# A graph network's adjacency stage: relation counts computed turned

### Which function is being tuned?

```python
def _L1_gnn_ref(H, edge_index, W):
    src, dst = (edge_index[0], edge_index[1])
    new_H = segment_sum(H[src], dst, num_segments=H.shape[0])
    return relu((H + new_H) @ W)
...
def _L3_gnn_ref(node_states, edge_index, edge_type_ids, W_self, b_self, W_msg, b_msg, rel_emb):
    rel_vec = rel_emb[clip(edge_type_ids, 0, 63)]
    msg = (node_states[src] + rel_vec) @ W_msg.T + b_msg
    agg = segment_sum(msg, dst, num_segments=n_nodes)
    agg = agg / maximum(deg, 1.0)[:, None]
    return node_states @ W_self.T + b_self + agg
```

### Which lines change?

The count matmul swaps its operands. The weights are now 128 columns that hold the second half of the source one-hots and the 64 relation one-hots, with a stride of 4 elements; the moved operand is the destination one-hots, 128 columns. The counts come out as relations by destinations, in partitions 64 to 127 of the bank; partitions 0 to 63 hold sums that nothing reads. The transposes and the first of ScalarE's two copies are gone, the remaining copy stands in step 2 of the next group, and the waits follow.

```diff
--- before.py
+++ after.py
@@ -296,7 +296,6 @@
         adjf = adjf_r[:, :].rearrange("p (r n) -> p r n", r=XBUF)
         identr = identr_r[:, :]
         crel = ring[:, 10240:10240 + 4 * 4 * P].bitcast(fp32).rearrange("p (r n) -> p r n", r=2)
-        crelT = XT[:, HC:HC + 2 * CT].rearrange("p (r n) -> p r n", r=2)
         adj3 = ring[:, 0:3 * ACH * 2 * P].bitcast(u8).rearrange("p (r n) -> p r n", r=3)
         crel3 = ring[:, 7680:7680 + 4 * 4 * P].bitcast(fp32).rearrange("p (r n) -> p r n", r=2)
 
@@ -545,8 +544,6 @@
         applied = sem("applied")
         acc = sem("acc")
         crel_cp = sem("crel_cp")
-        crel_tr = sem("crel_tr")
-        crelT_cp = sem("crelT_cp")
         crel_io = [sem(f"crel_io{n}") for n in range(2)]
         ag_ready = sem("ag_ready")
         post = sem("post")
@@ -790,7 +787,7 @@
             def rel_store(q):
                 w = even_width(q)
                 sp.wait_ge(crel_cp, q + 1)
-                sp.dma_start(crel_d[q][:, 0:w], crel[0:NREL, q % 2, 0:w]).then_inc(crel_io[q % 2], 16)
+                sp.dma_start(crel_d[q][:, 0:w], crel[P - NREL:P, q % 2, 0:w]).then_inc(crel_io[q % 2], 16)
 
             for n in range(BANKS * NCK):
                 q, c = n // NCK, n % NCK
@@ -1270,10 +1267,10 @@
 
             def rel_rows(q):
                 w = even_width(q)
-                act.wait_ge(crel_tr, q + 1)
+                act.wait_ge(rel_mm, (q + 1) * NB)
                 if q >= 2:
                     act.wait_ge(crel_io[q % 2], 16 * (q // 2))
-                C.copy(crel[0:NREL, q % 2, 0:w], bank(3 + q % 2)[0:NREL, 0:w]).then_inc(crel_cp, 1)
+                C.copy(crel[P - NREL:P, q % 2, 0:w], bank(5 + q % 2)[P - NREL:P, 0:w]).then_inc(crel_cp, 1)
 
             for q in range(BANKS):
                 w = even_width(q)
@@ -1289,10 +1286,8 @@
                         C.copy(adj_slot(s), adj_bank(s)[:, 0:w]).then_inc(adj_act, 1)
                     if q == 0 and b % 2 == 0 and HBANK - 1 + b // 2 < BANKS:
                         round_rows(1, HBANK - 1 + b // 2)
-                    if q and b == 9:
+                    if q and b == 2:
                         rel_rows(q - 1)
-                act.wait_ge(rel_mm, (q + 1) * NB)
-                C.copy(crelT[:, q % 2, 0:w // 2], bank(5 + q % 2)[:, 0:w // 2]).then_inc(crelT_cp, 1)
             rel_rows(BANKS - 1)
 
             normalise(2, X)
@@ -2523,7 +2518,7 @@
                 kind, K, past = min(L, 1), gen_own(L), gen_past(L)
                 if L == 1:
                     pe.wait_ge(ag_ready, BANKS)
-                    pe.wait_ge(crelT_cp, BANKS)
+                    pe.wait_ge(crel_cp, BANKS)
                     pe.wait_ge(rc_cp, 1)
                     for b in range(NB):
                         o = T.transpose(PS[:, b * P:(b + 1) * P], X[:, b, :], ident[:, :])
@@ -2556,8 +2551,8 @@
                 if b == 0:
                     pe.wait_ge(ohs_ready, q * JN + 2)
                     if q >= 2:
-                        pe.wait_ge(crelT_cp, q - 1)
-                    T.matmul(bank(5 + q % 2)[:, 0:even_width(q) // 2], zeros[0:1, 0:P], zeros[0:1, 0:even_width(q) // 2],
+                        pe.wait_ge(crel_cp, q - 1)
+                    T.matmul(bank(5 + q % 2)[:, 0:even_width(q)], zeros[0:1, 0:P], zeros[0:1, 0:even_width(q)],
                              start=True, stop=False, skip_group_check=True)
                 pe.wait_ge(ohs_ready, q * JN + b + 2)
                 if s == 3:
@@ -2572,7 +2567,7 @@
 
                 def hots(buf, to, d):
                     return (buf[:, 0:OH1].rearrange("p (n b) -> p n b", b=4)[:, :, d], to[:, d, :],
-                            buf[:, OH1:OH1 + CT].rearrange("p (n b) -> p n b", b=4)[:, :, d])
+                            buf[:, OH1 + CT - 4 * P:OH1 + CT].rearrange("p (n b) -> p n b", b=4)[:, :, d])
 
                 usual = (ohs[:, s % SBUF, :], hots_in[c % HBUF][:, :, b % ACH, :])
                 extra = (ohx[:, q % 2, :], hots_ex[:, q % 2, :, :])
@@ -2585,24 +2580,17 @@
                 o.then_inc(adj_mm, 1)
                 for d, blk in enumerate(both):
                     _, d1, r1 = hots(*usual, d)
-                    o = T.matmul(bank(5 + q % 2)[:, d * NREL:(d + 1) * NREL], d1, r1, start=False, stop=False, skip_group_check=True)
+                    o = T.matmul(bank(5 + q % 2)[:, d * P:(d + 1) * P], r1, d1, start=False, stop=False, skip_group_check=True)
                     if b == 0:
                         _, d1, r1 = hots(*extra, d)
-                        o = T.matmul(bank(5 + q % 2)[:, d * NREL:(d + 1) * NREL], d1, r1, start=False, stop=False, skip_group_check=True)
+                        o = T.matmul(bank(5 + q % 2)[:, d * P:(d + 1) * P], r1, d1, start=False, stop=False, skip_group_check=True)
                 o.then_inc(rel_mm, 1)
-
-            def rel_turned(q):
-                pe.wait_ge(crelT_cp, q + 1)
-                pe.wait_ge(ag_ready, q + 1)
-                for d in range(len(even(q))):
-                    o = T.transpose(bank(3 + q % 2)[0:NREL, d * P:(d + 1) * P], crelT[:, q % 2, d * NREL:(d + 1) * NREL], ident[:, :])
-                o.then_inc(crel_tr, 1)
 
             def apply1(s):
                 q, b = s // NB, s % NB
                 w = even_width(q)
                 if b == 0 and q >= 2:
-                    pe.wait_ge(crel_cp, q - 1)
+                    pe.wait_ge(ag_ready, q - 1)
                 if q == 0:
                     pe.wait_ge(xp_rest, b // 4 + 1)
                 pe.wait_ge(adjf_cp, s + 1)
@@ -2628,9 +2616,6 @@
                 for n in (s, s + 1):
                     if n < NS:
                         apply1(n)
-                        if n >= NB and n % NB == 7:
-                            rel_turned(n // NB - 1)
-            rel_turned(BANKS - 1)
             with pe.If(general == 1):
                 sums(1)
 
@@ -2653,11 +2638,10 @@
 
             def sums1_wait(i):
                 pe.wait_ge(ag_ready, (even_need(i) if i < 3 else BANKS))
-                if i == 3:
+                if i == 5:
                     pe.wait_ge(crel_cp, BANKS)
-                if i >= 5:
-                    pe.wait_ge(crelT_cp, BANKS)
                 if i == 0:
+                    act_copied(pe, NS - 1)
                     pe.wait_ge(rc_cp, 1)
 
             dense(post, sums1_wait, [(AG, W1[:, :])])
```

### What did one profiled run look like?

The page is one execution under the profiler, slowest core; times in us unless marked ns, Lnnn a source line. Parts: engine busy times, 40 slices in busy tenths (PEclk is TensorE's granted clock), DMA queues, the critical chain, the costliest instruction groups (busy, mean ns, idle before and its releaser), DMA issues.

```text
span 1088.0 us, 27899 instructions
## 1 busy us (share of the span) xinstructions
PE 1002.6 (92%) x10463; PEld 874.7 (80%) x10463; DVE 861.1 (79%) x1934; ACT 691.3 (64%) x1489; POOL 218.2 (20%) x260
## 2 busy tenths in 40 slices
PE   3798979699999999995999999779999999989997
PEld 3343557599999999995788889669999999976775
DVE  6875999988998989987766677788787888766754
ACT  3467765454555555456888888577677776776554
POOL 4501340000000000000000000126666666610000
PEclk9899999899999999997999999889999999999998
DMA  6000020366767677752866564235444445334232
GB/s 159 1 2 1 4 68 3 121 207 225 238 215 225 222 238 227 204 175 72 292 195 193 172 201 141 82 104 140 138 136 129 131 131 139 109 112 124 69 99 82
DMA packets 86925, 150.38 MB, mean 138 GB/s; under 512 B 14524, under 2 KB 58375, under 8 KB 86557
## 3 DMA queue, kind: packets, MB, share of 16 engines
q1 hardware_dynamic: 65609, 116.01, 35.9%
q10 hardware_dynamic: 16122, 22.16, 5.7%
q0 software_dynamic: 5056, 10.36, 3.9%
HBM read 112.56 MB, written 35.94 MB: 136 GB/s over the span
## 4 chain that ended last, share of the span: by engine, by line
PE 81%; DVE 10%; ACT 4%; issue 3%; DMA 2%; POOL 0%; POOLq 0%; DVEq 0%; SPq 0%; ACTq 0%
PE PS L2500 14%; PE PS L2705 14%; PE PS L2488 11%; PE PS L2688 8%; PE PS L2611 7%; PE PS L2791 6%; PE PS L2581 3%; PE PS L2588 3%; PE PS L2326 2%; PE PS L2339 2%; DVE ring L1659 2%; DVE vo L1663 2%; PE PS L2403 2%; ACT X L1227 1%; PE PS L2357 1%
## 5 line engine op out<-in xcount | busy, mean ns | idle before, releaser
L1151 ACT CAST vo<-XT 128x768 f32<-128x768 bf16 (+1 forms) x218 | 180.3, 827 | 163.7 <-PE PS L2705 64.2
L984 POOL DMA_INDIRECT XT<-tab,ring x158 | 159.9, 1012 | 113.5 <-PE PS L2705 60.2
L2500 PE MATMUL PS<-vo 128*128 128x133 f32 x1300 | 175.9, 284 | 1.2 <-ACT vo L1151 1.2
L2500 PEld LDWEIGHTS PS<-vo 128*128 128x128 f32 x1300 | 157.2, 191 | 1.4 <-issue 1.4
L2488 PE MATMUL PS<-kp,ring 128*128 128x132 bf16 x1950 | 146.7, 221 | 3.2 <-DVE ring L1631 1.7
L2705 PE MATMUL PS<-vo 128*128 128x128 f32 x984 | 132.8, 279 | 0.0
L2488 PEld LDWEIGHTS PS<-kp,ring 128*128 128x128 bf16 x1950 | 125.6, 97 | 5.4 <-DVE ring L1631 1.8
L1641 DVE TENSOR_TENSOR XT<-iotab,XT 128x768 bf16<-128x768 bf16 (+1 forms) x218 | 120.0, 551 | 3.2 <-DMA hots_d<-XT 1.5
L2705 PEld LDWEIGHTS PS<-vo 128*128 128x128 f32 x984 | 118.9, 191 | 3.0 <-issue 2.4
L2490 PE MATMUL PS<-SDP,ring 128*128 128x12 bf16 x650 | 110.2, 170 | 0.0
L1286 ACT CAST adjf_r<-PS 128x512 fp32r<-128x512 f32 (+1 forms) x175 | 92.4, 550 | 25.4 <-PE PS L2581 23.6
(11 more groups left out here) (350 smaller groups left out, 2008.6 us busy)
## 6 DMA issues: line engine op xcount, KB each, us to landing
ring<-rows_d SPq DMA_DIRECT2D x146, 416.0 KB, 5.8
hots_d<-XT ACTq DMA_DIRECT2D x108, 192.0 KB, 4.7
big<-hots_d SPq DMA_DIRECT2D x10, 640.0 KB, 5.3
XT<-hots_d SPq DMA_DIRECT2D x10, 640.0 KB, 4.8
adj_d<-ring SPq DMA_DIRECT2D x20, 320.0 KB, 2.4
big<-hots_d SPq DMA_DIRECT2D x8, 480.0 KB, 4.4
adj_d<-ring SPq DMA_DIRECT2D x15, 240.0 KB, 2.1
ring<-adj_d SPq DMA_DIRECT2D x11, 320.0 KB, 3.0
```

The source lines that it names most:

```text
L984: G.indirect_dma_start(far_rows[:, f % FBUF, :], None, tab[2], bass.IndirectOffsetOnAxis(ap=far_row[:, t:t + 1], axis=0)).then_inc(far_in[ ...
L1151: C.copy(ohd[:, k % 3, 0:n, :], ohb[:, k % 3, 0:n, :]).then_inc(hots_wide, 1)
L2500: T.matmul(bank(6 + b % 2)[:, 0:VW], ohd[:, k % 3, i, :], vals[:, k % 3, i, :], start=j == 0, stop=j == JN - 1).then_inc(scattered, 1)
```

### How long did it take before?

| what | value |
|---|---|
| median of the runs | 1088.47 us (1087.36 to 1089.75) |
| the profiled execution | 1089.84 us, its span 1088.0 us |
| TensorE busy, weight loads busy | 1002.6 us (92%), 874.7 us (80%) |
| VectorE, ScalarE, GpSimd busy | 861.1, 691.3, 218.2 us |
| adjacency stage | first adjacency matmul at 510.1 us, last at 678.7 us |
| in 610 to 635 us: TensorE, its weight loads, VectorE, ScalarE | 25.00, 21.68, 18.00, 20.63 us; granted clock 1.00 |
| chain of waits from 590 to 610 us | apply L2611 45.9%, adjacency L2581 22.8%, counts L2588 22.7%, L2618 4.2%, transposes L2598 2.2% (four at 603.8: 0.44 us) |

### What happened to the run time?

Run time stayed within half a per cent, down by 0.48%.

| what | before | after |
|---|---|---|
| median of 8 runs | 1089.45 us (1087.36 to 1091.51) | 1084.85 us (1082.58 to 1085.79) |
| span of the profiled execution | 1088.0 us | 1083.2 us |
| first adjacency matmul | 510.12 us | 510.42 us |
| first dense matmul of layer 1, behind the stage | 682.02 us | 676.86 us |
| from the one to the other | 171.90 us | 166.44 us |

The kernel became faster: the ratio is 0.9952 (95% interval 0.9940 to 0.9964), 4.6 us less. The forecast was 1091.0 us, 2.5 us more than the 1088.47 us known of the kernel before. The two profiles show that the difference arises between the first adjacency matmul and the first dense matmul: 5.5 us less there, 4.8 us less in the span.

What follows compares the result with a forecast made beforehand. The prediction took TensorE to bound the adjacency stage. Its terms, 5.5 + 0.8 + 0.3 - 2.4 - 1.1 = +3.1 us, less about half a microsecond for stalls, gave 1091.0 us, between 1086.5 and 1094.0.

Steps and rivals of the forecast that it cites:

- TensorE bounds the adjacency stage, and what it gains there reaches the end: Adjacency stage: TensorE busy for all of 25 us, alone in the chain of waits, so its gains or losses reach the end.
- The transposes lie on the path at 0.11 us each: Adjacency stage: 22 of the 25 removed transposes stand within it at 0.11 us each, saving 2.4 us.
- The dense matmuls behind the stage no longer wait for VectorE's copy: Stage's end: without the last three transposes the first dense groups start earlier, VectorE's next adds 1.1 us sooner.
- The opening matmul with twice the columns costs 0.3 us: Opening matmul of each of 7 groups clears twice the columns, adding 0.3 us in all.
- The turned count matmuls take the adjacency matmul's 60 ns instead of 53 ns: Adjacency stage: strided weights and 128 columns cost 7 to 10 ns more for each of 650 count matmuls, 4.5 to 6.5 us.
- up to 1.2 us more for the adjacency matmuls: Last adjacency matmul of each step, now followed by a strided load: at most 175 times 7 ns, 1.2 us.
- The strongest way to the other side: Adjacency stage: turned matmuls keep 53 to 58 ns, only the removals count, 1085.8 us; chance of faster 0.18.
- the alternation of loads: The opposing case's reason: count matmul pace belongs to loads alternating, not to their form, so 53 to 58 ns stays.
- the half microsecond of stalls at group changes: Group changes in the adjacency stage: about half a microsecond taken off the forecast sum for stalls.

### Why was the prediction wrong?

The main cause of the measured gain of 4.6 us is twofold. The removed transposes, with the wait they stood behind and less the wider opening matmul, gave 3.2 us of the adjacency stage. The turned count matmuls, forecast to cost about 6 us, gave 2.2 us, because the old ones moved columns with a stride, at half the rate. In the stage, TensorE needed 166.4 us where it had needed 171.9 us.

- TensorE bounds the adjacency stage, and what it gains there reaches the end: right. It was busy for all of 25 us before and after, and 5.5 us less in the stage became 4.8 us less in the span.
- The transposes lie on the path at 0.11 us each: right for the 22 inside the groups of destination blocks. With 18 of 25 left out of the kernel before, the stage was 1.7 us shorter and the time 2.6 us less (1.6 to 3.6); the 16 of them that stood inside groups gave 0.11 us each, which makes 2.4 us for the 22.
- The dense matmuls behind the stage no longer wait for VectorE's copy: right, with the size about right. From the start of the stage's last matmul to the first dense one it was 1.41 us and is now 0.11 us, so 1.3 us against the forecast 1.1 us. The wait put back alone made TensorE stand 0.65 us, the stage 0.8 us longer and VectorE's first add 0.86 us later (1.25 against 0.39 us behind its copy).
- The opening matmul with twice the columns costs 0.3 us: right in kind, too small. It took 0.08 to 0.11 us more in each of the six groups where it stands within the stage, 0.6 us.
- The turned count matmuls take the adjacency matmul's 60 ns instead of 53 ns, because strided weights are slow, 4.5 to 6.5 us and up to 1.2 us more for the adjacency matmuls: this is the step that failed, in size and in sign. The comparison that led to it (60 ns for four adjacency matmuls, 53 ns for four count matmuls, 55 ns for fifteen matmuls with contiguous weights in layer 2) laid the difference on the weights. It was read from the start of a group to the start of the next, and these starts mix two forms: read one by one inside a group, adjacency matmuls stood 56 ns apart and old count matmuls 60 ns, in the trace of the kernel before already. And contiguous weights in the turned product changed nothing: 1.981 us for two steps against 1.984 us, and 1084.86 us against 1084.85 us. The old count matmul was the slow one, by its moved operand: 64 contiguous columns in its place took 28 to 30 ns and brought the kernel to 1071.87 us, and 128 strided columns took 112 to 116 ns and brought it to 1119.43 us. Its 60 ns were the time of 64 columns at half rate and not a limit set by a load of weights. It also shifted some 20 ns from its own group of starts to the adjacency group behind it, which the reading booked as the slowness of the adjacency matmuls. The turned form takes 56 ns. With the old operands put back alone the stage took 168.7 us instead of 166.4 us.
- The strongest way to the other side was that the turned matmuls keep 53 to 58 ns, with 1085.8 us: at 56 ns this is what came to pass, and the time was 1084.85 us. The reason given for it, the alternation of loads, is not the one that the runs show, and that the number lies so near is in part luck. It holds no gain from the turned matmuls, which gave 2.2 us; its own terms make 1088.47 + 0.3 - 2.4 - 1.1 = 1085.3 us, not 1085.8; and the kernel before came to 1089.45 us in the comparison, 1 us more than was known.

With the terms as measured the sum of the stage is -2.2 (operands) - 2.4 (transposes inside the groups) - 1.3 (stage's end) + 0.6 (opening) = -5.3 us, against -5.5 us between the profiles. The 0.2 us left lie in the first group: with the old operands put back it was 0.16 us shorter than in the kernel before, and otherwise like kernels differ there by about 0.1 us. So nothing is left for the copies that moved on ScalarE, nor for the half microsecond of stalls at group changes which the forecast took off without a row.

The Trainium skill bears on two of these points. On TensorE: Matmul & The Clock Gate, section "Back-to-back issue gap", gives an isolated gap of 134 cycles for 128 columns and about 60 cycles for up to 64, which at 2.4 GHz are 56 and 25 ns; contiguous columns came to 55 to 56 ns and 28 to 30 ns here, so the trace agrees within a few ns. The 81 ns which the same section gives for 128 columns in a stream with weight loads does not show here; the measurement decides. The page SBUF — State Buffer of the Trainium skill, in its note on cachelines, holds that accesses run at full bandwidth with at least two hits in a line of 16 bytes, which a stride of 8 bytes gives. The moved operand of TensorE, at 55 against 26 ns for 64 more columns, did not run at full rate with that stride, so for this operand the measurement decides.

### What carries over to other kernels?

Before a pace is explained by weight loads, look at how the moved operand lies in memory: columns at a stride of 8 bytes took twice the time of contiguous ones, while strided weights cost nothing in the same stream, where matmuls of 56 ns cover their loads. When an operand has to be strided, make it the weights and move the contiguous one; if both can be contiguous, the shorter one is the one to move (64 contiguous columns would have been worth another 13 us here, before the price of writing them so). The time from a group's first start to the start of the next group is not the group's own pace alone: part of a slower form's time can show only behind its group, and it is then booked on the follower. So read the starts inside a group, compare the sum of a whole period, or look at the same group behind different predecessors.

### What did the runs show of the hardware?

- The moved operand with a stride of 4 bf16 elements goes at half rate: 0.41 ns a column contiguous (26 ns for 64), 0.86 ns strided (55 ns for 64). Inside a group of four the starts are 29 and 56 ns apart for 64 and 128 contiguous columns, 60 and 116 ns for strided ones. A matmul of the strided form lasts some 20 ns longer besides, which moves the starts around it; a cost of its own in the stream did not show.
- A strided load of weights shows 113 to 115 ns where a contiguous one shows 97 to 98 ns, and yet the stream does not slow: loads overlap with matmuls, and contiguous 128-column loads followed one another every 28 to 30 ns where the matmuls allowed it. How fast strided loads could follow one another was not tried.
- The first adjacency matmul of otherwise like kernels started between 509.0 and 511.9 us, so stages are compared by their length, not by when they end.
